# Two half-used products of the inner layers placed on 64 rows each, with the chain behind them in halves

**Profiler page.** One profiled execution on the slowest core, in us unless ns is written; L12 is line 12 of the kernel. 1 busy time (PEld: TensorE's weight loads), 2 busy tenths in 40 slices (PEclk: granted clock), 3 DMA queues, 4 the chain that ended last, 5 costly groups with the idle time before them and its releaser, 6 DMA issues.

```text
span 1093.6 us, 28349 instructions
## 1 busy us (share of the span) xinstructions
PE 999.4 (91%) x8608; PEld 701.7 (64%) x8608; DVE 796.2 (73%) x2405; ACT 670.2 (61%) x1578; POOL 552.1 (50%) x820
## 2 busy tenths in 40 slices
PE   2469999999999999999996989999999999999991
PEld 2356777777777787777763445666666666666661
DVE  5458888888888888888884698666666666666661
ACT  0168889888988989899996333444444444444440
POOL 2385777676776776767743223333333333333330
PEclk9879999999999999999998899999999999999996
DMA  7244555555655655555431000000000000000000
GB/s 241 81 124 128 151 145 153 156 136 150 159 143 145 157 146 153 150 152 151 122 83 44 1 0 1 11 16 16 14 14 14 15 16 16 16 16 16 16 17 16
DMA packets 78534, 90.26 MB, mean 83 GB/s; under 512 B 23936, under 2 KB 69600, under 8 KB 78176
## 3 DMA queue, kind: packets, MB, share of 16 engines
q1 hardware_dynamic: 78432, 89.02, 30.4%
HBM read 43.79 MB, written 6.24 MB: 46 GB/s over the span
## 4 chain that ended last, share of the span: by engine, by line
PE 77%; DVE 7%; SPq 4%; DMA 4%; issue 4%; ACT 3%; POOL 1%; ACTq 0%; DVEq 0%; POOLq 0%
PE tok_b L1075 14%; PE s_bank L1075 10%; PE pool_b L1075 9%; PE max_b L1075 8%; PE lat_b_ L1075 8%; PE turn_b L1075 7%; PE q_bank L1075 6%; PE ctx_b L1222 5%; PE ctx_b L1075 3%; SPq L305 2%; PE pool_b L1120 2%; DMA q_b<-max_hlT 2%; DVE res L992 2%; PE turn_b L1233 2%; DMA xT<-in_x_t 1%
## 5 line engine op out<-in xcount | busy, mean ns | idle before, releaser
L484 POOL TENSOR_TENSOR q_b<-q_b,q_a 128x508 f16<-128x508 f32 x144 | 165.9, 1152 | 303.2 <-ACT q_a L681 303.2
L681 ACT ACTIVATE q_a<-q_b 128x508 f16<-128x508 f32 x144 | 90.2, 627 | 195.0 <-DVE q_b L980 193.5
L866 DVE TENSOR_REDUCE row_max<-max_b 127x4 f32<-127x508 f32 x192 | 130.4, 679 | 55.4 <-PE max_b L1075 55.0
L1075 PE MATMUL tok_b<-w_tok_s,xT 96*128 96x192 f32 (+1 forms) x512 | 121.2, 364 | 29.2 <-DMA xT<-in_x_t 25.9
L594 ACT ACTIVATE stage<-s_bank,exp_scale 127x508 f32<-127x508 f32 x192 | 129.8, 676 | 6.7 <-PE s_bank L1075 5.4
L1075 PEld LDWEIGHTS tok_b<-w_tok_s,xT 96*128 96x128 f32 (+1 forms) x512 | 87.2, 203 | 43.1 <-issue 23.0
L366 POOL TENSOR_TENSOR wins<-wins,win_e 127x768 f32<-127x768 f32 x64 | 94.0, 1468 | 11.0 <-issue 10.2
L980 DVE SCALAR_TENSOR_TENSOR q_b<-turn_b,inner_scale,q_a 128x508 f32<-128x508 f32 x72 | 53.8, 747 | 49.2 <-PE turn_b L1075 48.6
L980 DVE SCALAR_TENSOR_TENSOR q_b<-lat_b_,inner_scale,q_a 128x508 f32<-128x508 f32 x72 | 53.8, 747 | 49.0 <-PE lat_b_ L1075 48.6
L1075 PE MATMUL s_bank<-q_a,lat_a 128*127 128x508 f16 x192 | 78.1, 407 | 11.3 <-ACT stage L594 5.9
L859 DVE TENSOR_TENSOR q_lows<-q_bank,q_pair 128x254 f16<-128x254 f32 x192 | 79.9, 416 | 11.6 <-ACT q_pair L574 9.1
(11 more groups left out here) (181 smaller groups left out, 3016.6 us busy)
## 6 DMA issues: line engine op xcount, KB each, us to landing
wins<-in_x SPq DMA_DIRECT2D x64, 384.0 KB, 3.5
q_a<-q_pair SPq DMA_DIRECT2D x256, 95.2 KB, 2.2
xT<-in_x_t SPq DMA_DIRECT2D x64, 192.0 KB, 3.0
q_b<-q_lows SPq DMA_DIRECT2D x128, 95.2 KB, 2.2
out<-res SPq DMA_DIRECT2D x16, 381.0 KB
z2T<-in_w SPq DMA_DIRECT2D x2, 1728.0 KB, 9.4
score<-score SPq DMA_DIRECT2D x64, 1.0 KB
lat_b<-lat_a SPq DMA_DIRECT2D x64, 15.9 KB, 2.4
```

Source lines behind the costliest of these rows:

```text
L484: pool.tensor_tensor(inner_lo[:, half_, :], inner[:, half_, :], inner_hi[:, half_, :], ALU.subtract).then_inc(s["inner_lo_done"], 1)
L681: act.activation(inner_hi[:, half_, :], inner[:, half_, :], ACT.Copy).then_inc(s["inner_hi_done"], 1)
L866: dve.tensor_reduce(row_max[:, n % 2, :].rearrange("p (a q) -> p q a", a=2)[:, 2 * u:2 * u + 2, :], max_bank[0:P, 0:UW].rearrange("p (q a ...
L1075: return pe.matmul(out_, lhsT, rhs, start=start, stop=stop)
```

**Timings so far.**

| what | value |
| --- | --- |
| time, median of 3 runs (lowest to highest) | 1096.61 us (1091.35 to 1097.57) |
| the profiled execution: time, span | 1095.47 us, 1093.6 us |
| busy, share of the span: TensorE, its weight loads | 91%, 64% |
| busy: VectorE, ScalarE, GpSimd | 73%, 61%, 50% |
| waits of TensorE from 600 us on, for GpSimd's `inner_los` | 8.5 us, 12 times |
| last sum of `res` on VectorE ends, span ends | about 1074 us, 1093.6 us |
| store of `res`, one of 16 | 381 KB |

**Task.**

```python
cw = jnp.zeros((T, E), x.dtype).at[jnp.arange(T)[:, None], indices].add(weights)
h1 = jnp.einsum('td,eid->tei', x2, w1)
h3 = jnp.einsum('td,eid->tei', x2, w3)
h = jax.nn.silu(h1) * h3
y = jnp.einsum('tei,edi,te->td', h, w2, cw)
z = jax.nn.silu(x2 @ sw1.T) * (x2 @ sw3.T) @ sw2.T
return (y + z).reshape(B, S, D)
```

**Patch.** The fifth product of an inner layer needs only the 64 rows that hold the last high features. The first layer's runs on rows 0 to 63. The second layer's becomes its first product, on rows 64 to 127, with its weights made there and its operand copied there by a DMA (`zd`, three buffers in the place of `q_pair`, 32 copies). `inners`, `inner_his` and `inner_los` work on 254 columns at a time, and `down` waits for each half. The loops of the rounds on all engines are written out.

```diff
+        zd = q_pair[:].rearrange("p a n -> p (a n)").rearrange("p (r n) -> p r n", r=3)
+        HALF = GW // 2
...
+            def copy_last_block(k):
+                if k < 2 * NG:
+                    g = k % NG
+                    if k < NG:
+                        sp.wait_ge(s["z2T_copied"], TB * (g + 1))
+                    if k >= 3:
+                        sp.wait_ge(s["h3_psum"], k - 2 if k < NG + 3 else NG + E * (k - NG - 2))
+                    sp.dma_start(zd[R:128, k % 3, :].rearrange("p (b n) -> p b n", b=TB),
+                                 z2T[0:R, TB * g:TB * g + TB, 1, :]).then_inc(s[f"zd_in{k % 3}"], 16)
...
+            for k in range(NG + 3):
+                copy_last_block(k)
+            for g in range(NG):
                 sp.wait_ge(s["acc_done"], E * (g + 1) + NG)
...
+                copy_last_block(NG + 3 + g)
...
             def inner_los(n, half_):
                 for m in range(2):
+                    pool.wait_ge(s["inner_hi_done"], 2 * n + m + 1)
...
+                    part = slice(m * HALF, (m + 1) * HALF)
+                    pool.tensor_tensor(inner_lo[:, half_, part], inner[:, half_, part], inner_hi[:, half_, part],
+                                       ALU.subtract).then_inc(s["inner_lo_done"], 1)
...
+                    rows, src = (slice(0, 128), 0) if tile == 0 else (slice(0, R), 1) if c == W1 else (slice(R, 128), 2)
+                    dve.scalar_tensor_tensor(lo[rows, tile, :], raw[rows, src, :], inverse[rows, c:c + 1],
+                                             hi[rows, src, :], ALU.mult, ALU.subtract).then_inc(s["ffn_lo"], 1)
...
+                for m in range(2):
+                    part = slice(m * HALF, (m + 1) * HALF)
+                    dve.scalar_tensor_tensor(inner[:, half_, part], banks[2 + half_][:, part], inner_scale[:],
+                                             silu[:, half_, part], ALU.mult, ALU.mult).then_inc(s["inner_done"], 1)
...
             def up(n, g, e, half_):
...
-                    split_product(banks[first + half_][:, 0:TB * P],
-                                  lambda tile, low: (lo if low else hi)[:, tile, cols],
-                                  lambda tile, low: z[:, :, tile, :]).then_inc(s[done], 1)
+                mm(h1, w1_hi[:, 0, cols], z[:, :, 0, :], stop=False)
+                mm(h1, w1_hi[:, 1, cols], z[:, :, 1, :], start=False, stop=False)
+                mm(h1, w1_hi[:, 2, cols], z[:, :, 2, :], start=False, stop=False)
+                mm(h1, w1_lo[:, 0, cols], z[:, :, 0, :], start=False, stop=False)
+                if n >= 2:
+                    pe.wait_ge(s["inner_done"], 2 * (n - 1))
+                pe.wait_ge(s[f"zd_in{k % 3}"], 16 * (k // 3 + 1))
+                mm(h1, w1_lo[0:R, 1, cols], z[0:R, :, 1, :], start=False).then_inc(s["h1_psum"], 1)
+                mm(h3, w3_lo[R:128, 1, cols], zd[R:128, k % 3, :], stop=False)
+                mm(h3, w3_hi[:, 0, cols], z[:, :, 0, :], start=False, stop=False)
+                mm(h3, w3_hi[:, 1, cols], z[:, :, 1, :], start=False, stop=False)
+                mm(h3, w3_hi[:, 2, cols], z[:, :, 2, :], start=False, stop=False)
+                mm(h3, w3_lo[:, 0, cols], z[:, :, 0, :], start=False).then_inc(s["h3_psum"], 1)
 
             def down(n, e, half_):
-                pe.wait_ge(s["inner_lo_done"], n + 1)
...
                 for b in range(TB):
+                    if b % 2 == 0:
+                        pe.wait_ge(s["inner_lo_done"], 2 * n + 1 + b // 2)
...
-            with pe.Fori(0, NG - 1) as g:
-                experts(g)
-            experts(NG - 1, last=True)
+            for g in range(NG):
+                experts(g, last=(g == NG - 1))
```

More of the change, by code:

```diff
@@ L232, in audio_tower @@
             "amax_part", "amax_done", "prep", "consts", "tok_ready", "attn_ready", "heads_ready", "ffn_scaled",
-            "ffn_hi", "ffn_lo",
+            "ffn_hi", "ffn_lo", "zd_in0", "zd_in1", "zd_in2",
             "xT_in0", "xT_in1", "wins_in0", "wins_in1", "shifted0", "shifted1",
@@ L338, in _ @@
             walk(step)
-            with sp.Fori(0, NG) as g:
+            def copy_last_block(k):
[7 more added lines that the diff above has]
+                                 z2T[0:R, TB * g:TB * g + TB, 1, :]).then_inc(s[f"zd_in{k % 3}"], 16)
+            sp.wait_ge(s["q_hi"], NU * B)
+            for r in range(RING):
+                sp.wait_ge(s[f"spread{r}"], 16 * 6 * ((B - 1 - r) // RING + 1))
+            for k in range(NG + 3):
+                copy_last_block(k)
+            for g in range(NG):
                 sp.wait_ge(s["acc_done"], E * (g + 1) + NG)
-                sp.dma_start(out[bass.ts(g, TB), :, :].rearrange("b p d -> p b d"),
-                             res[:, bass.ts(g, TB), :]).then_inc(s["stored"], 16)
+                sp.dma_start(out[TB * g:TB * g + TB, :, :].rearrange("b p d -> p b d"),
+                             res[:, TB * g:TB * g + TB, :]).then_inc(s["stored"], 16)
+                copy_last_block(NG + 3 + g)
             sp.wait_ge(s["stored"], 16 * NG)
@@ L478, in inner_los @@
             def inner_los(n, half_):
[L480 to L489, removed]
-                for m in range(2):
-                    inner_los(2 * q + m, m)
+                for m in range(2):
+                    pool.wait_ge(s["inner_hi_done"], 2 * n + m + 1)
+                    if n >= 2 and m == 0:
+                        pool.wait_ge(s["y_psum"], n - 1)
+                    part = slice(m * HALF, (m + 1) * HALF)
+                    pool.tensor_tensor(inner_lo[:, half_, part], inner[:, half_, part], inner_hi[:, half_, part],
+                                       ALU.subtract).then_inc(s["inner_lo_done"], 1)
+            for n in range(NE * NG):
+                inner_los(n, n % 2)
         @block.scalar
@@ L668, in silus @@
                 act.wait_ge(s["h1_psum"], n + 1)
-                if not isinstance(n, int) or n >= 2:
-                    act.wait_ge(s["inner_done"], n - 1)
+                if n >= 2:
+                    act.wait_ge(s["inner_done"], 2 * (n - 1))
                 act.activation(silu[:, half_, :], banks[half_][:, 0:TB * P], ACT.Silu,
@@ L675, in inner_his @@
             def inner_his(n, half_):
[L677 to L686, removed]
-                for m in range(2):
-                    silus(2 * q + m, m)
-                    inner_his(2 * q + m, m)
+                for m in range(2):
+                    act.wait_ge(s["inner_done"], 2 * n + m + 1)
+                    if n >= 2 and m == 0:
+                        act.wait_ge(s["y_psum"], n - 1)
+                    part = slice(m * HALF, (m + 1) * HALF)
+                    act.activation(inner_hi[:, half_, part], inner[:, half_, part],
+                                   ACT.Copy).then_inc(s["inner_hi_done"], 1)
+            for n in range(NE * NG):
+                silus(n, n % 2)
+                inner_his(n, n % 2)
         @block.vector
@@ L771, in split_lo @@
             def split_lo(part):
-                done = [p for i in sorted(HI_SPLITS) for p in HI_SPLITS[i]].index(part) + 1
+                last = ("w3", 2) if part == ("w3", 1) else part
+                done = [p for i in sorted(HI_SPLITS) for p in HI_SPLITS[i]].index(last) + 1
                 dve.wait_ge(s["ffn_hi"], done)
@@ L779, in split_lo @@
                     (c, raw, hi, lo), tile = ffn[part[0]], part[1]
-                    dve.scalar_tensor_tensor(lo[:, tile, :], raw[:, tile, :], inverse[:, c:c + 1], hi[:, tile, :],
-                                             ALU.mult, ALU.subtract).then_inc(s["ffn_lo"], 1)
+                    rows, src = (slice(0, 128), 0) if tile == 0 else (slice(0, R), 1) if c == W1 else (slice(R, 128), 2)
+                    dve.scalar_tensor_tensor(lo[rows, tile, :], raw[rows, src, :], inverse[rows, c:c + 1],
+                                             hi[rows, src, :], ALU.mult, ALU.subtract).then_inc(s["ffn_lo"], 1)
             def score_token(c, n):
@@ L979, in inners @@
                 dve.wait_ge(s["h3_psum"], n + 1)
-                dve.scalar_tensor_tensor(inner[:, half_, :], banks[2 + half_][:, 0:GW], inner_scale[:],
-                                         silu[:, half_, :], ALU.mult, ALU.mult).then_inc(s["inner_done"], 1)
+                for m in range(2):
+                    part = slice(m * HALF, (m + 1) * HALF)
+                    dve.scalar_tensor_tensor(inner[:, half_, part], banks[2 + half_][:, part], inner_scale[:],
+                                             silu[:, half_, part], ALU.mult, ALU.mult).then_inc(s["inner_done"], 1)
             def accumulate(n, g, e, half_):
                 dve.wait_ge(s["y_psum"], n + 1)
-                if not isinstance(n, int) or n >= 1:
+                if n >= 1:
                     dve.wait_ge(s["acc_done"], n)
@@ L1065, in experts @@
                     accumulate(n, g, e, e % 2)
-            with dve.Fori(0, NG - 1) as g:
-                experts(g)
-            experts(NG - 1, last=True)
```

(27 more changed lines are left out.)

**After the run.** The kernel now needs 0.6% less time.

The changed kernel takes 1089.5 us (median of 8 runs, 1085.83 to 1090.5) against 1094.7 us before (1091.35 to 1097.57): a ratio of 0.994, 95% interval 0.9921 to 0.9959. The gain is 5 us of 1095, where about 26 were forecast. The profiled execution has a span of 1084.9 us against 1093.6.

What follows compares the result with a forecast made beforehand. The prediction took TensorE to bound the expert stage and VectorE the shared stage. It summed 1096.6 - 26 (pair) + 1.4 (halved multiply) - 1 (earlier end) = 1071 us, range 1063 to 1086.

Steps and rivals of the forecast that it cites:

- a round loses one slot of 0.216 us: Expert stage, TensorE: the two 64-row products run together, saving 0.216 us in each of 128 rounds, 27.6 us in all.
- a few ns of skew: Expert stage: allowance for skew in each pair of 64-row products, lowering the forecast saving from 27.6 to 26 us.
- The comparison that misled: Attention products at L1222, four to a set on 32 columns: 277 ns each but 52 ns of TensorE busy time each.
- The bound: Expert stage: TensorE is busy 100.00 us of 100 and sets the end; a round takes 3.15 us.
- The smaller miss named in the forecast: Expert stage: the second weight load can't be hidden, half of the slot is lost again, 1084 us; no separate chance given.
- 16 x 0.085 = 1.4 us: Shared stage, 16 rounds: VectorE's multiply in halves adds about 0.085 us a round, costing 1.4 us.
- TensorE never waits for GpSimd's subtraction: Before the second layer: the halved chain already fits before the change, as TensorE never waits for it; no size given.
- the 1 forecast: End of the kernel: the halved chain before the second layer gains about 1 us.
- the forecast's strongest way to a slower kernel: Shared stage: copies of some 10 us each stretch 16 rounds by 6 us each, about 1165 us; slower overall 0.06.

**Why the prediction was wrong.**

**The main cause.** The two 64-row products run together, as forecast, but between products of 128 rows the change to 64 rows and back costs nearly as much as the overlap saves. Without the two products an expert round takes 2.73 us, with one pair 3.15, with two pairs in a row 3.36. So a pair costs 0.21 us, the time of one full product of 508 columns (a slot), and the way in and out another 0.21 (0.19 read from the weight loads). The two full products that were replaced cost 0.43. With all products on 128 rows again and the rest of the change kept, the kernel took 1086.57 us (0.9933 of before), with the whole change 1089.5 us (0.994): the pair brought nothing that the kernel's time shows. By the traces of these two kernels it saves 5 ns a round, about 0.7 us in all.

**The step that failed** is "a round loses one slot of 0.216 us", with the sum 128 x 0.216 = 27.6 us built on it, of which the forecast took 26 "for a few ns of skew". In place of 27.6 us stand the 0.7. The skew is indeed small, since both products start within 0.01 us. What was missed is the edge of the pair. In the trace the weights of 64 rows are loaded only 0.30 us after the full product ahead of them began, and the next full weights 0.32 us after that, where a step is 0.216 otherwise: 0.08 + 0.10 us lost, nearly the whole slot. Neither the second product of the pair nor the waits ahead of it are to blame. With one of the two left out, the kernel took 1085.88 us and the step was 0.32 us again; with the waits moved away it took 1086.63 us.

The Trainium skill has this rule, in TensorEngine Tiling (Array Packing), Key Properties: "Changing tiling mode (not just tile) drains the TensorE". By that rule, two changes a round stand against one slot saved. The traces agree that the change costs, here about 0.1 us each way; that it is a drain they don't show, since the ends of products are modelled.

**The comparison that misled.** The forecast took the 32-column products of the attention, 52 ns of busy time each, as proof of free overlap. The busy time of a group counts what the group's instructions cover, not the gap to its neighbours. The weight loads around one such group in the kernel before (start, us, operation) show the gap:

```profile
540.04 0.15 PEld L1222 LDWEIGHTS ctx_b<-stage,vals 127*17 127x17 f32 x8
540.40 0.13 PEld L1075 LDWEIGHTS s_bank<-q_a,lat_a 128*127 128x127 f16 x1 [0.21 <-issue]
```

Behind the group the next load of full width waits 0.21 us for nothing that the profile names. The same mark, "issue", stands ahead of both changes of row count after the change. It could have been a warning, though the mark alone doesn't give the price.

**The bound was right.** TensorE sets the expert round: the kernel without the two products took 1033.72 us, 5.7% less than before, and the other engines kept up.

**The smaller miss named in the forecast** (the second weight load can't be hidden, half a slot lost, 1084 us) had the right place and the wrong reason and size. The two loads of a pair go at the same time, and loads between 64-row products are hidden: with the pair issued twice, the second pair's are made at 851.36, beside those of the first at 851.35.

**The shared stage went the other way.** The forecast let the halves cost 16 x 0.085 = 1.4 us there. They do cost more than that: two multiplies of 254 columns take 0.87 us where one of 508 took 0.75, 0.12 a round. But the stage became 5.6 us shorter, 54.5 for 60.1 us, because the same 43 routing operations of VectorE fell from 26.84 to 19.55 us. In every round but the first, the first of them used to run into GpSimd's whole subtraction (1.15 us long) and took, in one round, 1.15 us for 0.62. There GpSimd ended 0.67 us after the operation's start, and in halves it ends 0.22 us after it. With the chain on whole widths again, and pair and loops as in the change, the kernel took 1094.33 us, 1.001 of before (0.9993 to 1.0027), and the 43 operations 26.43 us. So the halves are the gain, and the pair and the written-out loops together move nothing.

That GpSimd is what VectorE waits for is read from the times, since no run changed GpSimd's operation alone. The times are close: the operation on 448 columns ended 0.48 us behind GpSimd's end both before and after, whether it had begun 0.67 or 0.22 us ahead of that end, and the one on 64 columns 0.13 us behind it in both. The Trainium skill, SBUF — State Buffer, section Who interferes with whom, says that a VectorE instruction with two operands in SBUF contends with a GpSimd instruction that reads SBUF, and that the ports they share are an exclusive lock. By that rule the first routing operation waits for GpSimd's end and the accumulations, which read one operand from PSUM, do not; the trace agrees, with 1.15 us against 0.62 for the routing operation and two accumulations at 0.73 us both before and after. Two operands are not needed in every case here: a routing operation on 256 columns that reads one tensor, and that from SBUF, took 0.82 us beside the subtraction before and 0.37 after.

The forecast also said that TensorE never waits for GpSimd's subtraction. That holds for the expert rounds apart from the first and the last, but not for the shared ones: of the 8.5 us of such waits in the kernel before, 6.7 lie between 610 and 671 us, in the shared rounds and the first expert round. After the change 2.7 us are left of the 8.5. This is a small part of the gain: VectorE's idle time in the shared stage fell only from 4.1 to 3.5 us.

**What came as forecast.** The last round ended earlier: from the start of its first multiply to the end of the last sum 5.3 us before (1068.64 to 1073.96) and 4.5 after (1060.91 to 1065.40), a gain of 0.8 us for the 1 forecast. In the two traces the last sum ends 8.6 us earlier: 5.6 us in the shared stage, 0.8 in the last round and 2.1 in the expert rounds between them, of which the pair has 0.7. The medians differ by 5.2 us, since the profiled execution of the changed kernel was one of its faster ones (1086.71 us against the median of 1089.5). The copies landed in 2.3 us each and held nobody up, so the forecast's strongest way to a slower kernel, copies of 10 us each and about 1165 us in all, did not come near.

**What to carry to other kernels.**

Half-used products placed side by side need several pairs in a row to pay. Here one pair among full products just broke even at 508 columns, while a second pair right behind it cost one slot for two products; by these numbers two pairs would save about one slot against four full products (an estimate, no run did that). So count the entries and exits, and look for "issue" ahead of the weight loads around any packed group, before a slot is booked as saved.

Where VectorE sets a stage, look also at what GpSimd does beside it. Ending a GpSimd operation earlier, even at a higher busy total of the three engines in the chain, gave 5 us here that no busy share announced.

**What the runs showed of the hardware that was not expected.**

- The change from 128-row products to 64-row ones and back cost about 0.2 us each time, whether one 64-row product or two stood between the full ones (0.32 us from the 64-row load to the next full load in both; by the rounds, 2.73 us without a pair, 3.15 with one and 3.36 with two).
- In 64-row products, the loads of a second pair are made while the first pair runs, into the same rows (at 851.36 us, where the first pair's loads are at 851.35); the loads that waited around a pair were those of another row count.
- A VectorE operation of 0.62 us took 1.15 us, and one on 64 columns 0.88 for 0.35 us (at 623.81 us before, at 622.76 us after), when it began beside GpSimd's subtraction.
